# Second batch's context turned by one transpose per tile of a doubled copy, and its three jobs placed elsewhere

**Trace summary.** How to read it: one execution, slowest core, us unless ns; L and a number is a source line. 1 busy time by engine, 2 the same in 40 slices (tenths; PEclk the granted TensorE clock), 3 DMA queues, 4 the chain that set the end, 5 groups by cost and what they waited for, 6 DMA issues and landing times.

```text
span 200.3 us, 4243 instructions; the slowest of 8 cores (199.8 to 200.3 us)
## 1 busy us (share of the span) xinstructions
PE 188.3 (94%) x1691; PEld 143.5 (72%) x1691; DVE 108.5 (54%) x241; ACT 113.5 (57%) x278; POOL 53.4 (27%) x57
## 2 busy tenths in 40 slices
PE   8899999889899999999999899989999998989995
PEld 8766667747566665645388899878678786769994
DVE  4369777997465765401053351369888884123421
ACT  2145798246584476555344565432877768852662
POOL 4640655610099991000011300151000000104000
DMA  6999940000000799977980000499200000000000
GB/s 136 261 245 293 355 170 3 2 0 3 0 0 2 153 193 220 204 153 213 340 268 24 0 5 0 139 288 298 119 3 0 3 0 3 2 3 0 3 0 11
DMA packets 3874, 20.61 MB, mean 103 GB/s; under 512 B 577, under 2 KB 1061, under 8 KB 2831
## 3 DMA queue, kind: packets, MB, share of 16 engines
q1 hardware_dynamic: 3855, 20.35, 37.4%
HBM read 15.68 MB, written 0.06 MB: 79 GB/s over the span
## 4 chain that ended last, share of the span: by engine, by line
PE 72%; DVE 15%; ACT 4%; POOL 3%; issue 3%; DMA 2%; DVEq 0%; ACTq 0%
PE ps L1035 10%; PE ps L683 7%; PE ps L1323 7%; PE ps L1314 7%; PE ps L1028 6%; PE ps L1029 5%; PE ps L1237 5%; PE ps L1223 4%; PE ps L116 3%; DVE xa_MX L815 2%; DVE xa_MP L826 2%; PE ps L514 2%; PE ps L521 2%; DMA first_rows<-in_x 2%; PE ps L649 1%
## 5 line engine op out<-in xcount | busy, mean ns | idle before, releaser
L791 ACT ACTIVATE arena<-ps 125x448 f32<-125x448 f32 x96 | 48.0, 543 | 20.9 <-PE ps L1029 12.8
L826 DVE TENSOR_REDUCE xa_MP<-ps 112x1 f32<-112x500 f32 (+1 forms) x66 | 41.1, 674 | 15.1 <-PE ps L683 14.6
L1350 ACT ACTIVATE arena<-ps,consts 128x112 f32<-128x112 f32 x64 | 17.2, 358 | 11.9 <-PE ps L1323 11.9
L184 POOL TENSOR_TENSOR ln_rstd<-ln_var,minus_half 112x1 f32<-112x1 f32 x9 | 5.1, 568 | 59.6 <-DVE ln_var L168 59.6
L1035 PE MATMUL ps<-arena,ytw 125*64 125x448 f32 x96 | 20.6, 551 | 0.0
L116 PE MATMUL ps<-minus_half 128*128 128x128 f32 x132 | 19.8, 299 | 0.9 <-POOL euler L1581 0.9
L116 PEld LDWEIGHTS ps<-minus_half 128*128 128x128 f32 x132 | 18.3, 213 | 1.7 <-POOL euler L1581 0.9
L1223 PE MATMUL ps<-Q,KS 128*125 128x224 f32 x96 | 18.3, 285 | 0.7 <-ACT arena L791 0.4
L1223 PEld LDWEIGHTS ps<-Q,KS 128*125 128x125 f32 x96 | 15.6, 186 | 4.7 <-issue 1.8
L1028 PE MATMUL ps<-Q,YH 128*125 128x448 f32 x48 | 18.9, 394 | 0.0
L1029 PE MATMUL ps<-QM,YLM 128*125 128x448 f32 x48 | 17.5, 365 | 0.0
(11 more groups left out here) (173 smaller groups left out, 292.9 us busy)
## 6 DMA issues: line engine op xcount, KB each, us to landing
W<-in_w SPq DMA_DIRECT2D x4, 2048.0 KB
KS<-W SPq DMA_DIRECT2D x12, 375.0 KB, 6.8
arena<-in_a SPq DMA_DIRECT2D x2, 512.0 KB, 11.1
arena<-in_a SPq DMA_DIRECT2D x1, 1024.0 KB, 6.4
arena<-in_a SPq DMA_DIRECT2D x3, 256.0 KB, 7.6
V<-in_fold SPq DMA_DIRECT2D x1, 768.0 KB, 14.3
arena<-in_ctxT SPq DMA_DIRECT2D x1, 750.0 KB, 10.0
arena<-in_ctx SPq DMA_DIRECT2D x1, 672.0 KB
```

The lines of the kernel that those rows point to most:

```text
L791: nc.scalar.activation(K.PT[:, st % 2, i, :], K.ps[0:TT, self.SCORE_BANKS[n % len(self.SCORE_BANKS)], 0:UC], ACT.Exp, scale=self.scale).th ...
L826: nc.vector.tensor_reduce(K.xa_MP[rows, i:i + 1], K.ps[rows, self.MAX_BANKS[n % len(self.MAX_BANKS)], 0:KC], axis=AX.X, op=ALU.max).then_i ...
```

**Timings so far.**

| | us |
|---|---|
| median of 3 runs (lowest, highest) | 201.96 (201.66, 202.14) |
| the profiled execution's own time | 202.15 |
| its span, slowest core (all cores) | 200.3 (199.8 to 200.3) |
| granted TensorE clock, all cores | 1.0 |

**Computes.**

```python
# x: (16, 56, 128), ctx_512: (16, 1500, 64)
x = x + L0_xattn(ln(x), ctx_512)     # causal self-attention, FFN, then cross-attention:
#   yn = _ln(y, lny_g, lny_b)                        16 heads of 32, y = ctx_512
#   k, v = einsum('btc,hcd->bhtd', yn, wk), einsum('btc,hcd->bhtd', yn, wv)
#   o = softmax(q @ k^T * 32**-0.5) @ v ; x + o @ li1 ; then an FFN
x = x + L0_ffn(ln(x))                # 8 experts, top 2
x = x + L1_xattn(ln(x), ctx_512, ctx_512)            # 16 heads of 8
x = x + L1_ffn(ln(x))                # 8 experts, top 1
```

**Change tried.** For the second batch, Pool copies the 12 scaled tiles to `ytd`, each tile twice side by side (125 x 128), in the first columns of `W1`, which are free until Pool's split of the keys writes them. TensorE turns such a tile by one transpose onto all 128 partitions, where it made two products of the 64-column tile, one for each half. A tile's four transposes fill the bank as the eight products did. Pool's split now also waits until the last "y" job is through on TensorE, and the writing of ones into the second batch's `ytw` waits for the doubling only. The three jobs move from behind the third and (two of them, around the values) the sixth tile to behind the third, fifth and seventh.

```diff
+            elif i >= NKC:
+                pe.wait_ge(self.y_doubled, 1)
+                for j in range(4):
+                    last = nc.tensor.transpose(ps[:, bank, TT * j:TT * j + TT],
+                                               self.K.ytd[:, 4 * (i - NKC) + j, :, :].rearrange("p a c -> p (a c)"),
+                                               self.K.ident[0:TT, 0:TT])
             else:
-                pe.wait_ge(self.y_scaled[i // NKC], 1 if i // NKC else i + 1)
+                pe.wait_ge(self.y_scaled[0], i + 1)
                 for j in range(4):
                     for r in (slice(0, 64), slice(64, 128)):
                         last = nc.tensor.matmul(ps[r, bank, TT * j:TT * j + TT], self.K.ytw[:, 4 * i + j, :],
...
-    def pool_split(self, pool, n_keys):
+    def pool_split(self, pool, n_keys, n_turned):
         nc, K = self.K.nc, self.K
         pool.wait_ge(self.high_done, n_keys)
+        pool.wait_ge(self.mm_done, n_turned)
...
+    def pool_double(self, pool):
+
+        K = self.K
+        pool.wait_ge(self.y_scaled[1], 1)
+        K.nc.gpsimd.tensor_copy(K.ytd, self.batch(K.ytw, 1).unsqueeze(2).broadcast_to([TT, NTT, 2, CTX_C])
+                                ).then_inc(self.y_doubled, 1)
...
+    K.ytd = W1[0:TT, 0:2 * NTT * CTX_C].rearrange("p (t a c) -> p t a c", a=2, c=CTX_C)
...
-                      [(bg.mm_done, bg.after("y", NKC)), (bg.mm_done, bg.after("y", 2 * NKC))])
-    xa0 = CrossAttention(K, "xa0", 32 ** -0.5, xl0, bg, ((0, 2, 0), (1, 1, 0), (1, 1, 1)))
+                      [(bg.mm_done, bg.after("y", NKC)), (bg.y_doubled, 1)])
+    xa0 = CrossAttention(K, "xa0", 32 ** -0.5, xl0, bg, ((0, 2, 0), (1, 0, 1), (1, 2, 0)))
...
             xl0.pool_ones(pool, 0)
+            bg.pool_double(pool)
+            pool.wait_ge(bg.y_doubled, 1)
             xl0.pool_ones(pool, 1)
             xl0.pool_weights(pool)
-            bg.pool_split(pool, n_keys)
+            bg.pool_split(pool, n_keys, n_y)
```

More of the change, by code:

```diff
@@ L471, in __init__ @@
         self.var_ready, self.rstd_ready = s("bg_var_ready"), s("bg_rstd_ready")
-        self.y_scaled = [s(f"bg_y_scaled_{u}") for u in range(NB)]
+        self.y_scaled, self.y_doubled = [s(f"bg_y_scaled_{u}") for u in range(NB)], s("bg_y_doubled")
         self.split_high, self.split_low = s("bg_split_high"), s("bg_split_low")
@@ L603, in pool_scale @@
     def pool_scale(self, pool):
+        K = self.K
         pool.wait_ge(self.rstd_ready, 2)
-        self.K.nc.gpsimd.tensor_tensor(self.batch(self.K.ytw, 1), self.batch(self.y, 1), along(self.row(2, 1), CTX_C),
-                                       ALU.mult).then_inc(self.y_scaled[1], 1)
+        K.nc.gpsimd.tensor_tensor(self.batch(K.ytw, 1), self.batch(self.y, 1), along(self.row(2, 1), CTX_C),
+                                  ALU.mult).then_inc(self.y_scaled[1], 1)
+    def pool_double(self, pool):
+        K = self.K
+        pool.wait_ge(self.y_scaled[1], 1)
+        K.nc.gpsimd.tensor_copy(K.ytd, self.batch(K.ytw, 1).unsqueeze(2).broadcast_to([TT, NTT, 2, CTX_C])
+                                ).then_inc(self.y_doubled, 1)
 class CrossAttention:
```

**Predicted.** TensorE's chain of waits was taken to set the pace: 1.6 us from shorter jobs, plus 0.7 of idle time, less 0.2 of new wait, about 2.1, taken as 1.9, giving 200.1 us, range 199.5 to 201.3.

**Effect.** Faster: a run takes 1.0% less time than it did.

The changed kernel takes 199.91 us (median of 4 runs, 199.75 to 200.22) against 202.03 us before on the same chip (4 runs, 201.66 to 202.14). The ratio is 0.9895, interval 0.9879 to 0.9912: 2.12 us less. The profiled execution's span is 198.0 us against 200.3 us. One of the twelve executions of a kernel of the experiments, the one with the places alone, took 220.02 us at a granted clock of 0.86 on two cores; all the others that are told of here ran at 1.0, the ratios leave it out, and without it that kernel's median is 201.89 us in place of 201.91.

A forecast was written before the change was run, and what follows sets the result against it.

The forecast's parts named there:

- A job should hold TensorE for about 0.45 to 0.5 us: First unit of the first cross-attention: each of three jobs shrinks from 1.00 us, together giving back 1.5 to 1.65 us.
- The 0.74 us go too, and 0.1 to 0.3 us of new wait is likely ahead of the second job: Shared PSUM bank: TensorE's idle time ahead of the third job disappears, the second job gains a wait; counted +0.7 and -0.2 us.
- ScalarE may take back a tenth or two: First unit of the first cross-attention: ScalarE has little slack, so the summed gain of 2.1 us was lowered to 1.9.
- The doubling is off the path: Pool's copy of 1536 columns takes half of 2.69 us; Pool idles from 41.6 us, the first job needs it at 47.7.

**Why the prediction was right.**

**The cause.** The time goes by TensorE's chain in the stretch where the second batch's context is turned, and the change shortened that chain. Each of the three jobs that turn it is now four single-pass transposes in place of eight products of two passes: together they hold TensorE 1.48 us in the chain of waits in place of 3.07, a gain of 1.59 us. The idle time ahead of a job, spent waiting for the shared PSUM bank, went from 0.74 us (third job) to 0.33 us (second job), a further gain of 0.41 us. Nothing later absorbed it, and the time fell from 202.03 to 199.91 us, 2.12 us; 200.1 us had been predicted, with a range of 199.5 to 201.3.

**"A job should hold TensorE for about 0.45 to 0.5 us."** It held 0.43 us twice, and 0.62 us where it started behind a wait. The estimate came from four transposes of the same shape elsewhere in the kernel. With the jobs kept at their old places and only turned by transposes, the kernel took 200.74 us: 1.26 us of the 2.12 are there without moving anything.

**"The 0.74 us go too, and 0.1 to 0.3 us of new wait is likely ahead of the second job."** The third job no longer waits. The second waits 0.33 us, just above the range. VectorE ends its read of the bank 1.50 us behind the end of the first job, before and after, and a waiting job starts 0.10 us later. TensorE needed 1.46 us for what stands between the two jobs (from 48.73 us until it had done two tiles' scores and maxima products, 50.19 us) and now needs 1.28 (47.89 to 49.17 us), as the scores right behind a transposed job take 0.20 us in place of 0.40. So this 0.20 us, which the prediction did not price, went into the wait: with the jobs moved and the eight products kept the wait ahead of the second job was only 0.15 us. (Two tiles' scores stand between the first and the second job, not one as the prediction says.) The sum of the two steps (0.41 us measured, 0.5 us forecast) was close. What the prediction did not say is that this gain depends on the transposes. With the jobs moved and the eight products kept, the kernel took 201.91 us, no different from 202.00 us. The idle time fell by 0.59 us there too, but the narrow products (64 weight columns) then stood apart from the equally narrow values: two more changes from narrow to full-width passes cost TensorE 0.20 us each, and the values took 1.66 us behind scores in place of 1.50 behind a job. A transposed job is full-width, so only the change behind the values is left. In the changed kernel that one change saved and the slower values cancel to 0.04 us; the prediction put both at nothing, and that its sum held in spite of it is luck. The transposes alone gave 1.26 us, the places alone 0.09 us (no more than noise), and both together 2.12 us: some 0.77 us belong to the combination. With the old places and the transposes the wait ahead of the third job is 1.05 us, since ScalarE scales two weight tiles ahead of the read that frees the bank; the new places take that read ahead of the scalings.

**"ScalarE may take back a tenth or two."** It did not, and so the gain was 2.12 us, the prediction's sum of 2.1, and not the 1.9 that it settled on. In the changed kernel's chain there is no step of ScalarE in this stretch, and what is neither a job nor idle time shrank by 0.05 us.

**"The doubling is off the path."** Pool's copy took 1.46 us (1.35 us had been estimated) and ended 4.4 us before TensorE needed it. Pool's split began 2.6 us earlier than before, since the writing of the ones ahead of it no longer waits for the third job (it ran at 54.98 us before and at 43.02 us now).

**Why transposes, not doubling.** An expectation made later, that plain products of the doubled tiles would do almost as well, was wrong. It took the average of 0.0625 us of a 64-column pass for the price of a full-width pass. But the 64-column passes go in pairs, one for each half of the partitions side by side, and a pair starts every 0.107 us, about as often as a single full-width pass. Measured, a job of doubled tiles and plain products took 0.89 us and the kernel 201.23 us. The kernel before had the right price in its chain of waits: eight full-width passes of the experts in 0.88 us.

```profile
115.12 0.88 PE ps L1314 x8
115.99 0.88 PE ps L1323 x8
```

So 1.32 us of the 2.12 us (201.23 - 199.91) come from a transpose being one pass, and the doubled copy is what lets one transpose fill both halves of the partitions. The Trainium skill says in "TensorEngine Tiling (Array Packing)", section "Gotcha 2: Feature Incompatibilities", that column tiling excludes the transpose mode for float32 input; transposing the single 64-column tile twice was not run here.

**What to carry to other kernels.**

Count passes, and price them as they overlap, not by an average: in this kernel a float32 product with an identity is two passes and a transpose one, so turning data by products doubles the cost. Before moving a job, look at what width stands next to it, because narrow work placed among full-width work pays at each change (here 0.20 us on the way out and 0.16 us on the way in), and this can cancel the wait that the move removes. When several jobs share one PSUM bank, the next one waits for the reader that stands last in its engine's queue; making the job shorter lengthens that wait (here from 0.74 to 1.05 us) unless the place or the queue changes too.

**What the runs showed of the hardware.**

- 64-column float32 passes whose outputs alternate between the lower and the upper half of the partitions run two at a time: in the kernel before the two of a pair start 0.007 us apart and the pairs 0.107 us apart (125 columns streamed), and sixteen passes take 1.00 us. The values, whose passes stream 448 columns, start a pair every 0.376 us. The Trainium skill, "TensorEngine Tiling (Array Packing)", section "Key Properties", says that tiles can load weights and multiply in parallel, and the trace agrees.
- A full-width float32 pass goes at 0.107 us as a transpose and at 0.111 us in a product. The experts' passes (the two rows above) take 0.11 us both with 112 weight columns and 128 streamed and with 128 weight columns and 112 streamed; whether the loading or the streaming sets this was not isolated.
- Changing from 64-column to full-width passes costs 0.20 us: the first score pass behind takes 0.40 us in the chain in place of 0.20. The change the other way costs the values 0.16 us (1.66 in place of 1.50). Section "Key Properties" of the same page of the Trainium skill says that changing the tiling mode drains the engine. The traces agree in so far as the 0.20 us appear behind every narrow job and behind the values (at 52.18 us in the changed kernel), and never behind a full-width job; that it is this drain was not isolated.
- Twelve transposes among products left the granted clock at 1.00. The stretch in question of the changed kernel (span, PE, PEld, DVE, ACT, POOL busy, then granted clock, DMA share, GB/s):

```profile
42.00:60.00 18.00, 17.67 (x88) 11.10 (x89) 13.28 (x23) 13.39 (x29) 8.39 (x5) 1.00 0.00 1
```
